# Edge and shift one-hots stored by the first layer and fetched by the last stream of a graph network; parts of that stream placed further behind

## The edit

In layer 1 the edge one-hots have four buffers in place of three, and SyncE's queue stores each unit's pair (128 KB) to an array `ord` in DRAM, and each tile's shifts to `osd`; VectorE waits for a store to land before it writes a buffer again. In the last stream VectorE makes neither any more: the edge one-hots are fetched into three buffers (256 KB a unit) and the shifts into one. The order of that stream is new: `weigh` stands right behind `weight`, `low` (the subtraction) at the end of its own unit, `sum` in the unit after, behind that unit's `weigh`. The buffers of `ROW` are two in place of three. Of the expert inputs (`prepare`), VectorE's low part, the logits and the additions of the output bias are placed as followers behind the next steps of their list, as `h_lo` already was. Their instructions are the old ones. Two scratch tiles of layer 1 shrink.

```diff
--- before.py
+++ after.py
 RQ = 6
 RX = 12
 RA = 10
-RO = 3
+RO = 2
 RS = 4
+RH = 4
+RL = 3
 UPDATE_STATS = {0: 0, 4: 1, 12: 5}
 UPDATE_AHEAD = {0: (1, 2, 3, 4), 1: (5, 6), 2: (7, 8), 3: (9, 10), 4: (11, 12)}
 PASSES = ((0, 0), (0, 1), (1, 0))
...
     b.M1 = sb("M1", [P, NT])
     b.R1 = sb("R1", [P, NT])
     b.G = sb("G", [P, RU, 2, 257])
-    b.OR = sb("OR", [P, 3, 2, P])
+    b.OR = sb("OR", [P, RH, 2, P])
     b.WIN = sb("WIN", [P, RW, 257])
     b.OS = sb("OS", [P, 4, P])
     b.brow = sb("brow", [P, D])
...
     b.UV = sb("UV", [P, 2, 2, D])
     b.UVr = [sb("UVh", [P, 512], F32R), sb("UVl", [P, 512], F32R)]
     b.SQJ = sb("SQJ", [P, D], BF16)
-    b.WSJ = sb("WSJ", [P, D])
-    b.MSK = sb("MSK", [P, NT])
+    b.WSJ = sb("WSJ", [P, D], BF16)
+    b.MSK = sb("MSK", [P, 4])
     b.CNT = sb("CNT", [P, NT])
     b.IX = sb("IX", [P, 2], I32)
     b.RL = sb("RL", [P, 2])
...
     sp.dma_start(b.fb2[:, :], A["L0_ffn_b2"].partition_broadcast(P)).then_inc(S.consts, 16)
 
 
-def first_sp(nc, c, b, S, pieces):
-    for i, (off, src) in enumerate(pieces):
+def hot_out(S, u):
+    return (S.hot_out0, S.hot_out1, S.hot_out2, S.hot_out3)[u % RH]
+
+
+def first_sp(nc, c, b, S, plan, pieces, fast):
+
+    sp = nc.sync
+    on = Awaited(sp)
+
+    def fetch(i):
         if i >= 2:
-            nc.sync.wait_ge(S.w_lo, i - 1)
-        fetch_piece(nc, b.FWs[:, i % 2, :], src, S.w_in0 if i % 2 == 0 else S.w_in1)
+            on.wait_ge(S.w_lo, i - 1)
+        fetch_piece(nc, b.FWs[:, i % 2, :], pieces[i][1], S.w_in0 if i % 2 == 0 else S.w_in1)
+
+    def keep(u):
+        on.wait_ge(S.onehot, u + 1)
+        sp.dma_start(c.ord[u // 2][:, 256 * (u % 2):256 * (u % 2) + 256],
+                     b.OR[:, u % RH, :, :].rearrange("p a n -> p (a n)")).then_inc(hot_out(S, u), 16)
+
+    if not fast:
+        for i in range(len(pieces)):
+            fetch(i)
+        return
+    for step, *x in plan:
+        if step == "edges":
+            u, = x
+            if u < len(pieces):
+                fetch(u)
+            keep(u)
+        elif step == "shift":
+            t, = x
+            n = len(TW[t])
+            on.wait_ge(S.shift, t + 1)
+            sp.dma_start(c.osd[t][:, 0:P * n], b.OS[:, 0:n, :].rearrange("p a n -> p (a n)")).then_inc(S.shift_out, 16)
+    keep(NU)
+    for u in range(NU + 1 - RH, NU + 1):
+        on.wait_ge(hot_out(S, u), 16 * (u // RH + 1))
+    on.wait_ge(S.shift_out, 16 * NT)
 
 
 def first_pool(nc, c, b, S):
...
     ACC, X = c.ACC, c.X
 
     def onehot(u):
-        if u >= NU:
+        if u > NU:
             return
-        if u >= 3:
-            on.wait_ge(S.edge_mm, u - 2)
-        v.tensor_tensor(b.OR[:, u % 3, :, :], c.iotaf[:, :].unsqueeze(1).to_broadcast([P, 2, P]),
+        if u >= RH:
+            on.wait_ge(S.edge_mm, u - RH + 1)
+            on.wait_ge(hot_out(S, u), 16 * (u // RH))
+        v.tensor_tensor(b.OR[:, u % RH, :, :], c.iotaf[:, :].unsqueeze(1).to_broadcast([P, 2, P]),
                         c.REL[:, 2 * u:2 * u + 2].unsqueeze(2).to_broadcast([P, 2, P]), ALU.is_equal).then_inc(S.onehot, 1)
 
     def weights(i):
...
             t, = x
             if t:
                 on.wait_ge(S.tile_mm, t)
+                on.wait_ge(S.shift_out, 16 * t)
             tile_shifts(v, c, b, t).then_inc(S.shift, 1)
         elif step == "inputs":
             k, = x
...
 
     for t in range(2):
         put(("fetch_self", t), 0.0)
-    for j in range(RO - 1):
+    for j in range(RO):
         put(("row", j), 0.0)
     for w in range(4):
         put(("window", w), 0.0)
+    for j in range(RL):
+        put(("hot", j), 0.0)
+    put(("shift", 0), 0.0)
     put(("rowhot", 0), 0.0)
+    put(("row", RO), 0.0)
     put(("self", 0), 0.0)
     for i in range(NJ + 1):
         late = []
         if i < NJ:
             put(("factors", i), 0.6)
-            put(("onehot", i), 0.7)
-        if i:
-            put(("low", i - 1), 1.2)
-        if i < NJ:
-            if i + RO - 1 < NJ:
-                put(("row", i + RO - 1), 0.0)
             if i % 3 == 0:
                 for w in (2 * (i // 3) + 4, 2 * (i // 3) + 5):
                     if w < NV:
                         put(("window", w), 0.0)
             put(("weight", i), 0.4)
+            put(("weigh", i), 1.2)
         if i:
             put(("sum", i - 1), 1.2)
+            if i - 1 + RL < NJ:
+                put(("hot", i - 1 + RL), 0.0)
             if i % 3 == 0 or i == NJ:
                 w = (i - 1) // 3
                 put(("evac", w), 0.3)
                 waiting.extend(ready_after(w))
+        if i + 1 < NJ:
+            put(("rowhot", i + 1), 0.5)
+            if i + 1 + RO < NJ:
+                put(("row", i + 1 + RO), 0.0)
         for t in waiting[:1] if i < NJ else waiting:
-            put(("shift", t), 1.0)
             put(("tile", t), 1.3)
+            if t + 1 < NT:
+                put(("shift", t + 1), 0.0)
             late.append(t)
         del waiting[:len(late)]
-        if i + 1 < NJ:
-            put(("rowhot", i + 1), 0.5)
         if i < NJ:
-            put(("weigh", i), 1.2)
+            put(("low", i), 1.2)
         for t in late:
             put(("add", t), 0.6)
     parts[-1].extend(out)
...
     yield ("mom2_a", g), 0.8, ()
     yield ("mom2_b", g), 2.0, ()
     yield ("mom2_c", g), 0.5, ()
-    for s, cost in enumerate((1.7, 2.5, 2.5, 0.8, 1.5, 1.0, 1.0)):
-        yield ("prepare", g, s), cost, ()
+    late = {1: (("xrows_lo", g),), 2: (("logit", g),), 5: (("bo_add", g, 5),), 6: (("bo_add", g, 6),)}
+    for s, cost in enumerate((1.7, 2.5, 1.5, 1.2, 1.5, 1.0, 1.0)):
+        yield ("prepare", g, s), cost, late.get(s, ())
 
 
 def expert_stream():
...
         return late == ("ht_lo", *x) or late == ("rows_lo", x[0]) or late[0] == "taken" and late[1] < x[0]
     if step in ("turn_rows", "rows"):
         return late[0] == "rows_lo"
+    if step == "prepare":
+        return late[0] == "xrows_lo" and x[1] >= 2 or late[0] == "logit" and x[1] >= 3
     return step in ("mom2_a", "fetch_x") and late[0] in ("taken", "ht_lo")
 
 
...
     b.AR = sb("AR", [P, RA, D])
     b.G = sb("G8", [P, RP, 4, 272])
     b.WG = [sb("WGh", [P, 2, 4, 264], F32R), sb("WGl", [P, 2, 4, 264], F32R)]
-    b.OR2 = sb("OR2", [P, 2, 4, P], F32R)
+    b.OR2 = sb("OR2", [P, RL, 4, P], F32R)
     b.OT = sb("OT", [P, 2, 512], F32R)
     b.ROW = sb("ROW", [P, RO, 512], BF16)
     b.NDW = sb("NDW", [P, RN, 16], F32R)
...
                 on.wait_ge(S.rowhot, j - RO + 1)
             sp.dma_start(b.ROW[:, j % RO, :], c.relrow[j // 3, 512 * (j % 3):512 * (j % 3) + 512].partition_broadcast(P)).then_inc(
                 row_in(S, j), 16)
+        elif step == "hot":
+            j, = x
+            if j >= RL:
+                on.wait_ge(S.edge_mm, j - RL + 1)
+            sp.dma_start(b.OR2[:, j % RL, :, :].rearrange("p a n -> p (a n)").bitcast(F32), c.ord[j]).then_inc(hot_in(S, j), 16)
+        elif step == "shift":
+            t, = x
+            n = len(TW[t])
+            if t:
+                on.wait_ge(S.tile_mm, t)
+            sp.dma_start(b.OS[:, 0:n, :].rearrange("p a n -> p (a n)"), c.osd[t][:, 0:P * n]).then_inc(S.shift, 16)
         elif step == "fetch_self":
             t, = x
             if t >= RA:
...
             j, = x
             if j < NJ:
                 w, first, last = j // 3, j % 3 == 0, j % 3 == 2 or j == NJ - 1
-                on.wait_ge(S.onehot, j + 1)
+                on.wait_ge(hot_in(S, j), 16 * (j // RL + 1))
                 on.wait_ge(S.weighed, j + 1)
                 if first and w:
                     on.wait_ge(S.evac, w)
                 for u in range(4):
-                    pe.matmul(PB[2][:, 0:264], b.OR2[:, j % 2, u, :], b.WG[0][:, j % 2, u, :],
+                    pe.matmul(PB[2][:, 0:264], b.OR2[:, j % RL, u, :], b.WG[0][:, j % 2, u, :],
                               start=(first and u == 0), stop=False)
-                    ins = pe.matmul(PB[2][:, 0:264], b.OR2[:, j % 2, u, :], b.WG[1][:, j % 2, u, :],
+                    ins = pe.matmul(PB[2][:, 0:264], b.OR2[:, j % RL, u, :], b.WG[1][:, j % 2, u, :],
                                     start=False, stop=(last and u == 3))
                 ins.then_inc(S.edge_mm, 1)
         elif step == "factors":
...
             factors = i + 1
         elif step == "tile":
             t, = x
-            on.wait_ge(S.shift, t + 1)
+            on.wait_ge(S.shift, 16 * (t + 1))
             on.wait_ge(S.evac, TW[t][-1] + 1)
             on.wait_ge(S.factor, factors)
             if t:
...
     AR, XR = b.AR, b.XR
     bank_of = rounds_of(plan)
 
-    def onehot(j):
-        if j >= 2:
-            on.wait_ge(S.edge_mm, j - 1)
-        v.tensor_tensor(b.OR2[:, j % 2, :, :], c.iotaf[:, :].unsqueeze(1).to_broadcast([P, 4, P]),
-                        c.REL[:, 4 * j:4 * j + 4].unsqueeze(2).to_broadcast([P, 4, P]), ALU.is_equal).then_inc(S.onehot, 1)
-
     def rowhot(j):
 
         on.wait_ge(row_in(S, j), 16 * (j // RO + 1))
...
```

(64 more changed lines are left out.)

## The computation

```python
x = x + L0_gnn(layernorm(x), src, dst)
...
def L0_gnn(feat, W1, W2, b, src, dst):              # layer 1 of the kernel
    t1 = feat @ W1
    msg = (t1[src] + feat[src] * feat[dst] @ W2) / (sqrt(out_deg[src]) * sqrt(out_deg[dst]))
    agg = segment_sum(msg, dst, n)
    embed = leaky_relu(where(in_cnt > 0, t1 + agg, 0) + b)
    return embed / max(norm(embed), 1e-12)
x = x + L0_ffn(layernorm(x))                        # gelu FFN of the nodes chosen by a top-k
x = x + L1_gnn(layernorm(x), edge_index)
...
def L1_gnn(x, edge_index, ...):                     # edges in the last stream
    h = (layer_norm(x) @ W).reshape(N, 8, 32)       # with self loops
    e = leaky_relu(a_src[src] + a_dst[dst], 0.2)
    alpha = exp(e - emax[dst]) / segment_sum(exp(e - emax[dst]), dst)
    out = segment_sum(h[src] * alpha, dst) + xn @ W_res + bias
    out = layer_norm(out)
    return out + gelu(out @ ffn_w1 + b1) @ ffn_w2 + b2
x = x + L1_ffn(layernorm(x))                        # 8 experts, three layers each, in the last stream
...
def L1_ffn(x, ...):
    w = softmax(mean(x, axis=0) @ Wr + br)
    h = relu(bn(x @ W1[e])); h = relu(bn(h @ W2[e])); y = h @ Wo[e] + bo[e]
    return sum over e of w[:, e] * y[e]
```

## Where the time went without the edit

| what | value |
|---|---|
| time, median of 3 | 3,533.45 us |
| the profiled execution's own time | 3,539.26 us |
| its span | 3,537.3 us |
| mean granted TensorE clock | 0.893 |
| busy: TensorE, weight load, VectorE, ScalarE, GpSimd | 2,868.6, 2,530.7, 2,375.5, 1,484.6, 1,755.9 us |
| layer 1, 600 to 1,200 us: TensorE, VectorE, GpSimd busy; DMA share | 521.8, 324.8, 441.4 us; 0.35 |
| last stream, 2,200 to 2,700 us: TensorE, VectorE, ScalarE, GpSimd busy | 446.4, 395.1, 280.0, 236.4 us |
| the same stretch: granted clock; DMA share; moved | 0.94; 0.55; 167 GB/s |
| gathers: layer 1 (782), last stream (784), mean of one | 984 ns, 1,143 ns |

### Profiler output for the unedited kernel

The page is one execution under the profiler, slowest core; times in us unless marked ns, Lnnn a source line. Parts: engine busy times, 40 slices in busy tenths (PEclk is TensorE's granted clock), DMA queues, the critical chain, the costliest instruction groups (busy, mean ns, idle before and its releaser), DMA issues.

```text
span 3537.3 us, 50534 instructions
## 1 busy us (share of the span) xinstructions
PE 2868.6 (81%) x17241; PEld 2530.7 (72%) x17241; DVE 2375.5 (67%) x5596; ACT 1484.6 (42%) x2692; POOL 1755.9 (50%) x1651
## 2 busy tenths in 40 slices
PE   5378888898988735656888889898898979899898
PEld 5347777776877634646777878787787968788786
DVE  9835554654555448467777877878788777877644
ACT  1002332332332412322555546555555655556554
POOL 5077777777777202276543544445544544444000
PEclk9979998998999856856989999999999989999899
DMA  9343333333333102655655555555565554555333
GB/s 301 95 123 102 102 103 103 103 102 103 103 101 104 36 16 87 180 148 139 196 165 159 170 154 177 180 157 174 151 183 167 174 172 147 183 165 174 113 113 125
DMA packets 259788, 490.93 MB, mean 139 GB/s; under 512 B 73341, under 2 KB 164991, under 8 KB 259523
## 3 DMA queue, kind: packets, MB, share of 16 engines
q1 hardware_dynamic: 181475, 272.65, 24.0%
q0 software_dynamic: 75168, 211.78, 21.4%
q10 hardware_dynamic: 2880, 3.15, 0.3%
HBM read 441.32 MB, written 46.10 MB: 138 GB/s over the span
## 4 chain that ended last, share of the span: by engine, by line
PE 35%; DVE 12%; issue 5%; ACT 4%; POOL 1%; DMA 0%; DVEq 0%; POOLq 0%; ACTq 0%
PE PB L109 25%; PE PB L1936 2%; PE PB L1909 2%; PE PB L1911 2%; DVE WGl L2234 2%; POOL G L1880 1%; DVE G L2228 1%; ACT TFm L2145 1%; ACT WGh L2074 1%; PE PB L1924 1%; DVE H2l L2381 1%; DVE H1l L2381 1%; DVE OR L2196 1%; DVE XR L2393 1%; DVE OT L2204 1%
## 5 line engine op out<-in xcount | busy, mean ns | idle before, releaser
L1880 POOL DMA_INDIRECT G<-tab,SRCL x784 | 896.4, 1143 | 914.5 <-DVE WGl L2234 699.6
L638 POOL DMA_INDIRECT G<-tab,SRCL x782 | 769.8, 984 | 316.4 <-issue 301.9
L2145 ACT ACTIVATE TFm<-PB,BIA,SCL 128x512 f32<-128x512 f32 (+1 forms) x416 | 313.3, 753 | 499.5 <-PE PB L109 481.0
L658 PE MATMUL PB<-G,OR 128*128 128x257 f32 x782 | 270.9, 430 | 145.1 <-DMA G<-tab,SRCL 126.8
L109 PE MATMUL PB<-MW,H2h 128*128 128x256 f32 x1568 | 319.7, 301 | 71.1 <-DVE H2l L2381 70.7
L109 PE MATMUL PB<-H1h,MW 128*128 128x512 f32 (+1 forms) x832 | 318.6, 425 | 35.1 <-DVE H1l L2381 34.0
L109 PEld LDWEIGHTS PB<-MW,H2h 128*128 128x128 f32 x1568 | 258.0, 200 | 87.4 <-DVE H2l L2381 74.6
L2234 DVE TENSOR_TENSOR WGl<-G,WGh 128x1056 fp32r<-128x1056 f32 x196 | 246.2, 1256 | 104.2 <-ACT WGh L2074 103.9
L1909 PE MATMUL PB<-WGh,OR 128*128 128x264 f32 x784 | 237.3, 326 | 93.2 <-DVE WGl L2234 80.3
L109 PE MATMUL PB<-YTMh,MW 128*128 128x512 f32 (+1 forms) x832 | 300.2, 403 | 0.0
L2074 ACT CAST WGh<-G 128x1056 fp32r<-128x1056 f32 x196 | 210.0, 1071 | 161.4 <-DVE G L2228 160.9
(11 more groups left out here) (339 smaller groups left out, 7889.9 us busy)
## 6 DMA issues: line engine op xcount, KB each, us to landing
MW<-msplit SPq DMA_DIRECT2D x312, 512.0 KB
ROW<-relrow SPq DMA_DIRECT2D x196, 128.0 KB
G<-tab,SRCL POOLq DMA_INDIRECT x1566, 2.8
msplit<-MWS SPq DMA_DIRECT2D x24, 512.0 KB, 3.6
tab<-ACC SPq DMA_DIRECT2D x7, 896.0 KB, 5.5
resd<-RSG SPq DMA_DIRECT2D x49, 128.0 KB, 1.8
RI<-resd SPq DMA_DIRECT2D x49, 128.0 KB
AR<-tab SPq DMA_DIRECT2D x49, 128.0 KB, 3.6
```

The lines of the kernel that those rows point to most:

```text
L638: po.indirect_dma_start(b.G[:, u % RU, q, 0:256], None, c.tab0, bass.IndirectOffsetOnAxis(ap=c.SRCL[:, 2 * u + q:2 * u + q + 1].bitcast(U3 ...
L658: pe.matmul(PB[w % 2][:, 0:257], b.OR[:, u % 3, 0, :], b.G[:, u % RU, 0, :], start=first, stop=False)
L1880: po.indirect_dma_start(b.G[:, j % RP, u, :], None, c.tab1, bass.IndirectOffsetOnAxis(ap=c.SRCL[:, 4 * j + u:4 * j + u + 1].bitcast(U32), ...
L2145: a.activation(b.TM[:, m, 0:n], PB[of][:, 0:n], ACT.Relu, bias=b.BIA[:, l, q:q + 1], scale=b.SCL[:, l, q:q + 1]).then_inc(relu, 1)
```

## Measured

The kernel now needs 0.7% more time.

The changed kernel takes 3,561.19 us (median of 10 runs, 3,553.03 to 3,573.93), the kernel before 3,535.85 us in the same comparison. The ratio is 1.007 with a 95% interval of 1.0052 to 1.0087: slower by 25 us. The profiled execution has a span of 3,558.5 us, against 3,537.3.

A forecast was written before the change was run, and what follows sets the result against it. No engine was taken as full; late VectorE hand-overs stop TensorE. From 3,533 us: 65 off for waits, 20 for ramp and other waits, plus 5 for fetches and 10 for stores, gives 3,463 us, range 3,390 to 3,535.

The forecast's parts named there:

- What bounds the stream: Last stream, from about 1,550 us: no engine is full; TensorE, busy 446 of 500 us, stops for late VectorE hand-overs.
- That VectorE has less to do: Last stream: VectorE loses one-hots and shifts, 139.5 us or 12% from 1,750 to 3,200 us, about 180 us overall.
- I take half of the 133 us as gone, 65 us: Matmuls' four largest waits for VectorE, 1,750 to 3,200 us, together 133 us: half disappears, 65 us off the time.
- That the new order helps: Last stream: low part and sum stand further apart, one of two reasons given for the 65 us off the waits.
- The fetches: Last stream: some 60 MB, with 170 GB/s flowing there, mostly hide behind three buffers and cost 5 us.
- The stores: Layer 1: 51 MB go through another queue than the gathers; 10 us added for them and their last wait.
- The rival that the prediction had named: Layer 1: stores slow gathers to 1,143 ns, 125 us, ending at about 3,585 us; chance of slower by over 0.2%: 0.11.

## Looking back

### Why the prediction was wrong

The forecast was 3,463 us, some 70 us faster than the kernel before; the change is 25 us slower (3,561.2 against 3,535.9 us). The main cause: the change deletes two steps with their costs, 0.7 for each unit's edge one-hot and 1.0 for each tile's shifts, from the edge list of a plan that mixes three lists in proportion to such costs. That moved the other steps of all three lists against each other. With the two costs kept as empty places the same change took 3,486.5 us in place of 3,561.2, so their loss costs 75 us, more than the change gains elsewhere. Step by step from the kernel before: the stored and fetched one-hots alone took 19 us off, the new order of the edge steps with the late expert inputs took 29 us more off, and the two lost costs added 75 us. That sums to 27 us slower; 25 were measured.

- **What bounds the stream** was read rightly: no engine is full, and TensorE stops for subtractions of VectorE that come late. That VectorE has less to do came true, but less of it than said: from 1,500 us on its busy time fell by 148 us (1,513 to 1,366), not by about 180. The 358 removed instructions lasted 191 us, each counted by itself; the rest of that time had overlapped other instructions of VectorE.
- **The step that failed** is "I take half of the 133 us as gone, 65 us". The 133 us are the four largest waits of TensorE's matmuls for VectorE between 1,750 and 3,200 us. The step took the plan as fixed but for the steps that the diff names, and it took the amount of VectorE's work as what delays TensorE. With every other instruction of TensorE, VectorE and ScalarE held in its old place, the stored and fetched one-hots made the kernel 19 us faster (3,515.7 against 3,534.6 us), not 70, and the four waits together fell by 14 us, not by 65. The one-hot had in part stood where VectorE would else wait: for ScalarE's copy of the weighted rows it then waited 127.8 us in place of 84.4 between 1,750 and 3,200 us. In the changed kernel the largest of the four, the wait for the low part of the experts' second hidden layer, even rose, from 53.0 to 86.8 us.
- **That the new order helps** (the low part and the sum stand further apart) is true by little. In the kernel before, the new edge order alone gave 6 us (3,529.4 against 3,535.6). With the fetch, the new order and the late expert inputs together gave 29 us with the empty places (3,515.7 to 3,486.5) and 24 without them (3,584.9 to 3,561.2). But the late inputs with the old edge order lost 46 us (3,515.7 to 3,561.3). The order and the inputs thus do not add up; each also moves the other's steps in the plan.
- **The fetches**, sized at 5 us, cost 9 us, their waits in SyncE's queue included: with 193 of 196 fetches of edge one-hots left out the kernel took 3,506.9 us in place of 3,515.7.
- **The stores**, sized at 10 us, cost nothing that shows: layer 1's last gather starts at 1,173.8 us, before at 1,177.2. The rival that the prediction had named, layer 1's gathers slowed by the stores and a time of about 3,585 us, fell as well: a gather took 979 ns on average, before 984 ns, though the DMA share between 600 and 1,200 us rose from 0.35 to 0.54. The time ended on that rival's side, but for a reason that the prediction had not named.

What is shown is that the mixing proportions carry the loss, by two pairs of kernels that differ in nothing else: 69 us with the old edge order and inputs (3,515.7 to 3,584.9), 75 us with the new ones (3,486.5 to 3,561.2). In a third pair, with the old edge order and late inputs, which also differs in the place of one step more, there is no difference beyond the noise (medians 3,561.3 and 3,573.9 us, single runs 3,552.7 to 3,574.3 and 3,563.0 to 3,578.0, in two comparisons). So the size hangs on the rest of the plan, and empty places are no gain by themselves.

What is not shown is which of the moved steps does it. VectorE's wait for the factors goes with it in the pair of the whole change (144 us with the empty places, 202 without, between 1,750 and 3,200 us), yet that wait stood at 151 us, between 1,700 and 3,300 us, in a kernel that lost nothing by it. What both pairs share is a part of TensorE's idle time. From 1,500 us on it grew by 49 us in the first pair and by 42 us in the second. Ahead of the shift product it grew by 14 and 18 us (22.9 to 36.4 and 20.7 to 38.4 us), ahead of the products that read the experts' second hidden layer by 7 and 14 us (64.3 to 71.7 and 93.8 to 107.4 us). The plans fit the first of these: without the empty places the shift product stands behind ScalarE's copy of the window sum with no product of the two dense lists between them in 37 of 49 tiles in place of 16, and in 18 in place of 3. That is not the cause by itself either: the changed kernel with its subtraction moved back ahead of the next unit's weights has 31 such tiles and stands 69 us ahead of the shift products, and it took 3,531.2 us. No run moved single steps under fixed proportions to settle it. TensorE's busy time grew as well, by 20 and 29 us.

The Trainium skill, in Perfetto Trace Analysis under Optimization Strategies, advises to optimize the engines that keep the matmul engine waiting. Here that engine was VectorE by the waits, and taking 12% of its work away gave 19 us. Moving steps of the same instructions changed the time by 6 to 75 us. The trace agrees with the advice in its direction, and shows that it does not say how much time a lighter engine gives back.

### What to carry to other kernels

Where a static plan interleaves several streams by estimated costs, deleting a step changes the place of every other one. Keep the deleted step's cost as an empty place first, measure the saving alone, and tune the order as a change of its own. Work taken from an engine that only waits in turn with others is worth what it delays, not what it lasts, and a wait of such an engine is a loss only if the engine behind it then stands still: follow the chain to the engine with the most work before pricing it. A count or a wait that fits one pair of kernels should be held against every other pair before it is called the cause.

### What the runs showed of the hardware

The length of a gather that GpSimd issues in the last stream went with what VectorE did at that moment, and not with the DMA traffic. From 1,750 to 3,200 us a gather took 1,151 ns on average before (DMA share 0.55) and 1,055 ns after (share 0.64). The gathers of this stretch, first of the kernel before, then of the changed kernel (line, engine, count, busy us, mean ns, idle before):

```profile
L1880 POOL DMA_INDIRECT G<-tab,SRCL x598 | 688.5, 1151 | 760.1 <-DVE WGl L2234 618.2 <-issue 141.9
```

```profile
L1939 POOL DMA_INDIRECT G<-tab,SRCL x595 | 628.0, 1055 | 822.5 <-DVE WGl L2287 683.4 <-issue 139.1
```

It is not VectorE's busy time as a whole that decides. With the new edge order alone, in the kernel before, VectorE was busy 1,137 of the 1,450 us, before 1,139, at the same DMA share of 0.55, and the mean fell from 1,151 to 1,090 ns. With the fetch and the late expert inputs in the old edge order VectorE was busy 1,007 us, in the changed kernel 1,013, and the mean was 1,126 ns against 1,055. The same gathers, sorted by the VectorE instruction that was running when they started, show what does (count and mean):

| VectorE at the gather's start | kernel before | changed kernel |
|---|---|---|
| idle | 89, 948 ns | 262, 945 ns |
| the experts' sum `XR`, with one input from PSUM | 54, 947 ns | 70, 944 ns |
| subtraction `H2l`, both inputs in SBUF, 0.67 us | 66, 1,279 ns | 39, 1,169 ns |
| product `weigh`, both inputs in SBUF, 1.22 us | 87, 1,618 ns | 72, 1,484 ns |

A gather can outlast that instruction and meet the next one, so the means are not the effect of one instruction alone. A gather during which VectorE had no instruction at all took 950 ns at most before (59 of them) and 956 ns after (132). So the mean fell because more gathers started while VectorE was idle and fewer while it worked on two inputs from SBUF. The Trainium skill, SBUF — State Buffer, section "A bandwidth-pool intuition that's wrong (but worth ruling out)", states that GpSimd's descriptor writing stops while VectorE holds a shared port. That would fit; the traces show the lengths and not the port.

TensorE's clock went with the mixing of the steps. From 1,500 us on TensorE's busy time was 1,747 us at a granted clock of 0.90 in the change and 1,718 us at 0.91 with the same instructions better mixed. Such a mean is made of two levels: in the traces the granted clock is either full or half (2.4 or 1.2 GHz). In the change a stretch of 50 us in which TensorE was busy 40.7 us had a clock of 0.86, the next one, busy 49.4 us, had 1.00 (length; TensorE, weight load, VectorE, ScalarE, GpSimd busy; granted clock, DMA share, GB/s):

```profile
2250.00:2300.00 50.00, 40.73 (x210) 33.99 (x209) 35.04 (x84) 22.32 (x33) 20.86 (x20) 0.86 0.72 217
2300.00:2350.00 50.00, 49.39 (x342) 45.50 (x342) 37.44 (x71) 35.25 (x59) 21.83 (x21) 1.00 0.66 202
```
